# Pooled convolution of the first and last x tile as nine full-width products, with the spreading matrices loaded as int8

### What is the reference?

```python
def _L0_tok_ref(x, conv_w, conv_b):          # x: 128 images, 64x64, 128 channels
    y = conv_general_dilated(x, conv_w, (1, 1), [(1, 1), (1, 1)],      # 3x3, each channel by itself
                             dimension_numbers=('NHWC', 'HWIO', 'NHWC'), feature_group_count=C) + conv_b
    y = reduce_window(y, 0.0, add, (1, 8, 8, 1), (1, 8, 8, 1), 'VALID') / 64     # 8x8 mean pooling
    return y.reshape(b, -1, C)                                         # 64 tokens an image

h = _L0_tok_ref(x, conv_w, conv_b)
h = concatenate([broadcast(cls_tok), h], axis=1)                       # 65 tokens
h = h + _L0_attn_ref(_layernorm(h), W_proj, W_filt)   # three stages: FFT filter over tokens, times a projection
h = h + _L0_ffn_ref(_layernorm(h), Wg, W1, ...)       # layer norm, all 8 experts of 512 hidden units (gelu),
                                                      # the best 2 weighted, layer norm of x + combined
return h
```

### Which lines change?

For tiles 0 and 7 the 18 products of the two halves become nine, each with a 128x128 matrix (`whole`) that covers all 128 windows, written to 128 contiguous columns; the semaphore between the halves goes. The other six tiles keep their products. Nine matrices more don't stay in SBUF: `spread` holds either the nine of tiles 0 and 7 or the ones of tiles 1 to 6. Both sets are loaded at the start as one int8 array (9 x 128 + 1472 columns, 328 KB) into the space of two experts' first weights; ScalarE (ACT) casts the first set to float32 before tile 0, and the second after the convolution of tile 0. The first-weight load of expert 6, and what stands behind it in its queue, waits for the second cast. After the convolution of tile 6 the nine matrices are loaded once more, as float32 (576 KB), for tile 7. The schedule's numbers change with it.

```diff
@@ constants @@
     spread = [np.kron(np.kron(images, along_rows[a]), along_cols[b, 8 if (a, b) == (1, 1) else n])
               for a in range(3) for b, _, n in COL_TERMS]
+    both = (down, np.eye(NWIN), up)
+    whole = [np.einsum("pq,hjk->hpjqk", np.kron(np.eye(IMG), both[a]), both[b].reshape(2, HALF, NWIN)).reshape(P, P)
+             for a in range(3) for b in range(3)]
...
-        "spread": np.concatenate(spread, 1).astype(np.float32),
+        "spread": np.concatenate(whole + spread, 1).astype(np.int8),
+        "whole": np.concatenate(whole, 1).astype(np.float32),
@@ stage_graph @@
+    put("DMA", 2500, 0, "load_whole", after=[("conv", TILES - 2, 0)])
...
+    for n in range(2):
+        put("ACT", (1300, 1700)[n], (-11, 0)[n], "spread_cast", 0, n,
+            [("load_spread", 0, 0), ("conv", 0, 0) if n else None])
...
-            put("PE", 4100 if nt == 1 else 2500, w, "conv", t, 0,
-                [("terms", t, TERM_OPS - 1), old("pooled", g - 2), ("load_mixer", 0, 0)])
+            put("PE", 2100 if nt == 1 else 2500, w, "conv", t, 0,
+                [("terms", t, TERM_OPS - 1), old("pooled", g - 2),
+                 ("spread_cast", 0, 0 if t == 0 else 1), ("load_whole", 0, 0) if t == TILES - 1 else None])
@@ buffers and loads @@
+        pair_cols = spread_d.shape[1] - TERMS * P
+        spread = sb("spread_sb", [P, pair_cols])
...
+        spread_8 = w1_stage[:, SPREAD_HOME:NE, :].rearrange("p e n -> p (e n)").bitcast(mybir.dt.int8)\
+            [:, 0:spread_d.shape[1]]
...
-        mixer_w = [(dft[:, :, :], dft_d.rearrange("p (a b) -> p a b", a=2)),
-                   (idft[:, :, :], idft_d.rearrange("p (a b) -> p a b", a=2)), (spread[:, :], spread_d),
+        mixer_w = [(spread_8, spread_d), (dft[:, :, :], dft_d.rearrange("p (a b) -> p a b", a=2)),
+                   (idft[:, :, :], idft_d.rearrange("p (a b) -> p a b", a=2)),
@@ sync @@
             for e in range(NE):
+                if e == SPREAD_HOME:
+                    eng.wait_ge(S["spread_cast"], 2)
                 eng.dma_start(w1_stage[:, e, :], w1[:, e, :]).then_inc(w1_loaded[e], 16)
...
+            eng.wait_ge(S["conv_summed"], TILES - 1)
+            eng.dma_start(spread[:, 0:TERMS * P], whole_d).then_inc(S["spread_loaded"], 16)
@@ convolve @@
                 eng.wait_ge(S["terms_ready"], TERM_OPS * (t + 1))
-                if t == 0:
-                    eng.wait_ge(S["mixer_loaded"], MIXER_W)
+                if t < 2:
+                    eng.wait_ge(S["spread_cast"], t + 1)
+                if t == TILES - 1:
+                    eng.wait_ge(S["spread_loaded"], 32)
                 wait(eng, S["pooled_ready"], g - 1)
+                if plain(g):
+                    o = bank[CONV_BANK][:, g % 2 * N:g % 2 * N + P]
+                    for n in range(TERMS):
+                        last = mm(o, terms[:, n, :], spread[:, n * P:(n + 1) * P], n == 0, n == TERMS - 1)
+                    last.then_inc(S["conv_summed"], 1)
+                    return
...
@@ scalar @@
+                if stage == "spread_cast":
+                    lo, n = ((0, TERMS * P), (TERMS * P, pair_cols))[k]
+                    eng.wait_ge(S["spread_loaded"], 16)
+                    wait(eng, S["conv_summed"], k)
+                    act(spread[:, 0:n], spread_8[:, lo:lo + n]).then_inc(S["spread_cast"], 1)
```

More of the change, by code:

```diff
@@ L45 @@
 FFN1_COLS = 256
+SPREAD_HOME = NE - 2
 F32 = mybir.dt.float32
@@ L185, in stage_graph @@
         if t == 0:
-            put("DMA", 3800, 0, "load_mixer")
+            put("DMA", 1000, 0, "load_spread")
+            put("DMA", 2000, 0, "load_mixer")
         if t == 2:
             for e in range(NE):
-                put("DMA", 1700, 0, "load_w", 0, e)
+                put("DMA", 1700, 0, "load_w", 0, e, [("spread_cast", 0, 1) if e == SPREAD_HOME else None])
+    put("DMA", 2500, 0, "load_whole", after=[("conv", TILES - 2, 0)])
     first = -20
@@ L387, in build @@
 def build(nc, x, cls_row, cls_col_d, conv_w, conv_b, w_proj, w_filt, w_gate, w1, b1, w2, b2_blocks,
-          ln_g, ln_b, out_g, out_b, ident_d, centre_d, dft_d, idft_d, pe_mats_d, iota_d, spread_d, out):
+          ln_g, ln_b, out_g, out_b, ident_d, centre_d, dft_d, idft_d, pe_mats_d, iota_d, spread_d, whole_d, out):
     ctx = ExitStack()
@@ L422, in build @@
         coef_all = sb("coef_all", [P, TERMS, CH])
-        spread = sb("spread_sb", [P, spread_d.shape[1]])
+        pair_cols = spread_d.shape[1] - TERMS * P
+        spread = sb("spread_sb", [P, pair_cols])
         terms = sb("terms", [P, TERMS, CH])
@@ L512, in build @@
         CLS_FFN2_BANK = FFN2_BANK[0]
-        S = {n: sem(n) for n in """consts_loaded mixer_loaded out_w_loaded fills coef_steps
-            rows_added cols_added whole_added terms_ready half_summed conv_summed diag_ready coef_spread coef_ready
+        S = {n: sem(n) for n in """consts_loaded spread_loaded spread_cast mixer_loaded out_w_loaded fills coef_steps
+            rows_added cols_added whole_added terms_ready conv_summed diag_ready coef_spread coef_ready
             pooled_ready pooled_transposed h0_ready norm_steps projected proj_copied
@@ L546, in build @@
                  (ln_gc[:, :], ln_g), (ln_bc[:, :], ln_b)]
-        mixer_w = [(dft[:, :, :], dft_d.rearrange("p (a b) -> p a b", a=2)),
-                   (idft[:, :, :], idft_d.rearrange("p (a b) -> p a b", a=2)), (spread[:, :], spread_d),
+        mixer_w = [(spread_8, spread_d), (dft[:, :, :], dft_d.rearrange("p (a b) -> p a b", a=2)),
+                   (idft[:, :, :], idft_d.rearrange("p (a b) -> p a b", a=2)),
                    (b2s[:, :, :], b2_blocks), (b1s[:, :, :], b1)]
         out_w = [(out_gr[:, :], out_g.partition_broadcast(P)), (out_br[:, :], out_b.partition_broadcast(P))]
-        CONSTS, MIXER_W, OUT_W = 16 * len(consts + small), 16 * len(mixer_w), 16 * len(out_w)
+        CONSTS, MIXER_W, OUT_W = 16 * len(consts + small), 16 * (len(mixer_w) - 1), 16 * len(out_w)
         windows = x.rearrange("b (i r) (j m) c -> (b i) r j (m c)", r=POOL, m=POOL)
@@ L583, in _ @@
             load_tile(0)
-            for dst, src in mixer_w:
-                eng.dma_start(dst, src).then_inc(S["mixer_loaded"], 16)
+            for n, (dst, src) in enumerate(mixer_w):
+                eng.dma_start(dst, src).then_inc(S["mixer_loaded" if n else "spread_loaded"], 16)
             for t in (1, 2):
@@ L752, in convolve @@
                 eng.wait_ge(S["terms_ready"], TERM_OPS * (t + 1))
-                if t == 0:
-                    eng.wait_ge(S["mixer_loaded"], MIXER_W)
+                if t < 2:
+                    eng.wait_ge(S["spread_cast"], t + 1)
+                if t == TILES - 1:
+                    eng.wait_ge(S["spread_loaded"], 32)
                 wait(eng, S["pooled_ready"], g - 1)
-                o = bank[CONV_BANK][:, g % 2 * N:g % 2 * N + nt * P].rearrange("p (m j) -> p m j", j=NWIN)
[L757 to L777, removed]
@@ new lines, in convolve @@
+                if plain(g):
[4 more added lines that the diff above has]
+                    return
+                o = bank[CONV_BANK][:, g % 2 * N:g % 2 * N + nt * P].rearrange("p (m j) -> p m j", j=NWIN)
+                h, at = t - GROUP_START[g], 0
+                pieces = []
@@ new lines, in convolve @@
+                for a in range(3):
+                    for b, lo, width in COL_TERMS:
+                        size = NWIN if (a, b) == (1, 1) else width
+                        pieces.append((a, b, lo, width, size, at))
+                        at += BLOCKS * size
+                pieces.sort(key=lambda piece: piece[0:2] != (1, 1))
+                for a, b, lo, width, size, at in pieces:
+                    m = spread[:, at:at + BLOCKS * size].rearrange("p (m j) -> p m j", j=size)
+                    first = (a, b) == (1, 1) and h == 0
+                    j0 = h * HALF - lo
+                    j1 = j0 + (NWIN if first else width)
+                    j0, j1, cut = max(j0, 0), min(j1, NWIN), max(-j0, 0)
+                    last = mm(o[:, :, j0:j1], terms[:, 3 * a + b, :], m[:, :, cut:cut + j1 - j0], first,
+                              h == 1 and (a, b) == (2, 2))
```

### Where does the old version spend its time?

The page is one execution under the profiler, slowest core; times in us unless marked ns, Lnnn a source line. Parts: engine busy times, 40 slices in busy tenths (PEclk is TensorE's granted clock), DMA queues, the critical chain, the costliest instruction groups (busy, mean ns, idle before and its releaser), DMA issues.

```text
span 271.8 us, 4786 instructions; the slowest of 8 cores (268.6 to 271.8 us)
## 1 busy us (share of the span) xinstructions
PE 226.3 (83%) x1695; PEld 206.9 (76%) x1695; DVE 177.3 (65%) x482; ACT 109.9 (40%) x307; POOL 93.6 (34%) x122
## 2 busy tenths in 40 slices
PE   0059859999799899299999974999999899999960
PEld 0026858899698787188989964989999789999950
DVE  0055992899995888889998789999783413413000
ACT  0025001103567520135554437445352655587750
POOL 0001970003689643510322177033115212133533
PEclk9999975999979999779999999999998599999995
DMA  3999999999797960059799029930000010000000
GB/s 76 220 315 281 355 309 315 333 238 302 186 345 260 262 235 12 0 151 274 268 244 306 1 64 226 248 104 0 1 2 0 0 23 0 2 0 2 0 21 10
DMA packets 15783, 40.70 MB, mean 150 GB/s; under 512 B 3056, under 2 KB 5136, under 8 KB 15760
## 3 DMA queue, kind: packets, MB, share of 16 engines
q1 hardware_dynamic: 12752, 37.69, 47.5%
q10 hardware_dynamic: 3008, 2.71, 4.0%
HBM read 39.86 MB, written 0.53 MB: 149 GB/s over the span
## 4 chain that ended last, share of the span: by engine, by line
PE 53%; DVE 17%; POOL 9%; DMA 6%; issue 5%; ACT 5%; ACTq 4%; POOLq 0%; DVEq 0%
PE bank L699 52%; DVE xb L1157 6%; DMA xb<-in_x 6%; POOL acc L685 3%; DVE xb L1175 3%; ACT hid L901 3%; POOL w_lo L665 2%; ACTq L930 2%; POOL cls_hid L661 2%; POOL rstd L608 2%; ACTq L557 2%; DVE xb L1186 1%; DVE prod L1266 1%; DVE terms L1203 1%; ACT scaled L901 1%
## 5 line engine op out<-in xcount | busy, mean ns | idle before, releaser
L901 ACT ACTIVATE hid<-bank,b1s 128x256 f32<-128x256 f32 (+2 forms) x160 | 57.1, 433 | 48.6 <-PE bank L699 46.2
L699 PE MATMUL bank<-w2s,hid 128*128 128x128 f32 x512 | 66.6, 279 | 1.0 <-ACT scaled L901 0.7
L699 PEld LDWEIGHTS bank<-w2s,hid 128*128 128x128 f32 x512 | 62.0, 194 | 2.1 <-issue 1.2
L685 POOL TENSOR_TENSOR acc<-acc,scaled 128x256 f32<-128x256 f32 (+1 forms) x40 | 29.7, 744 | 82.9 <-ACT scaled L901 81.9
L1157 DVE TENSOR_TENSOR xb<-xb 128x1024 f32<-128x1024 f32 x40 | 50.5, 1287 | 3.0 <-DMA xb<-in_x 2.9
L699 PE MATMUL bank<-spread_sb,terms 128*128 128x128 f32 (+5 forms) x180 | 30.0, 333 | 5.8 <-DVE terms L1203 5.7
L699 PEld LDWEIGHTS bank<-spread_sb,terms 128*128 128x128 f32 (+1 forms) x180 | 28.0, 235 | 7.6 <-DVE terms L1203 6.9
L699 PE MATMUL bank<-xn_hi,w_hi 128*128 128x256 f32 x96 | 31.4, 327 | 1.4 <-DVE xn_lo L1292 0.8
L1175 DVE TENSOR_TENSOR xb<-xb 128x384 f32<-128x384 f32 (+2 forms) x32 | 29.8, 930 | 0.7
L699 PE MATMUL bank<-xn_lo,w_hi 128*128 128x256 f32 x96 | 27.7, 288 | 0.0
L699 PE MATMUL bank<-xn_hi,w_lo 128*128 128x256 f32 x96 | 27.6, 288 | 0.0
(11 more groups left out here) (129 smaller groups left out, 315.1 us busy)
## 6 DMA issues: line engine op xcount, KB each, us to landing
xb<-in_x SPq DMA_DIRECT2D x48, 512.0 KB, 11.0
xb<-in_x SPq DMA_DIRECT2D x24, 256.0 KB, 9.8
xb<-in_x ACTq DMA_DIRECT2D x8, 256.0 KB, 14.7
w_stage<-in_w SPq DMA_DIRECT2D x8, 256.0 KB, 13.9
w2s<-in_w SPq DMA_DIRECT2D x8, 256.0 KB, 14.3
spread_sb<-in_spread SPq DMA_DIRECT2D x1, 736.0 KB, 15.6
out_dram<-ot ACTq DMA_DIRECT2D x6, 64.0 KB, 3.3
hid<-in_w_proj SPq DMA_DIRECT2D x1, 256.0 KB, 4.9
```

The lines of the kernel that those rows point to most:

```text
L685: eng.tensor_tensor(acc[:, g % 2, 0:nt], acc[:, g % 2, 0:nt], scaled[:, k % 2, 0:nt, :], ALU.add)\
L699: return nc.tensor.matmul(o, lhsT, rhs, start=start, stop=stop)
L901: return nc.scalar.activation(o, i, f, **kw)
```

### How fast was the old version?

| what | value |
|---|---|
| time, median of 3 runs | 276.94 us (276.16 to 277.38) |
| time of the profiled execution | 273.81 us |
| its span on the slowest core | 271.8 us (all cores 268.6 to 271.8) |
| PE / DVE / ACT / POOL busy | 226.3 / 177.3 / 109.9 / 93.6 us |
| products with `spread_sb`, all 8 tiles | 180 matmul records, 30.0 us busy |
| load of `spread_sb` | 736 KB, landed 15.6 us after its issue |

### Faster or slower?

The edit saved 2.6% of the run time.

| | before | after |
|---|---|---|
| time, median | 276.55 us (274.27 to 277.38, 4 runs) | 268.78 us (268.70 to 269.26, 4 runs) |
| ratio, 95% interval | | 0.9735 [0.9675, 0.9796] |
| profiled execution | 273.81 us, spans 268.6 to 271.8 | 268.70 us, spans 261.9 to 266.7 |
| mean granted clock, median of each die | 0.938, 0.942 | 0.963, 0.960 |

The change takes 7.8 us, 2.65%, where 4.9 us were forecast.

A forecast was written before the change was run, and what follows sets the result against it. TensorE was taken to set the pace in the first and last tiles' convolutions. Last tile 3.1 plus first tile 2.3 minus 0.5 for the second cast gives 4.9 us: 276.94 becomes 272.0 us, range 268.5 to 276.2.

The forecast's parts named there:

- Half the records, half the time: First and last convolutions: 18 of 36 records go, saving 3.9 us in the first tile, about 3.1 in the last.
- with its slower clock: Last tile's convolution: 18 records at 130 ns take 2.3 us, with the slower clock rather 2.7; about 3.1 us saved.
- How much of the first tile's gain arrives: Behind the first convolution: half to two thirds of 3.9 us, 2.3 us, since DVE, POOL and DMA set much there.
- The costs: Two ACT casts, some 1.5 and 1.9 us: first in ACT's idle stretch, second competing with group 0's mixer, charged 0.5 us.
- The late load: Before tile 7's convolution: its 576 KB move while the DMA share is 0.01, off the path.
- The lighter early queue: Loads at the start: 408 KB less, 1.3 us at 309 GB/s, worth little.
- The named risk, a reordered schedule: Fixed schedule: an engine waits behind the second cast or late load; some 6 us lost gives 278 us; slower 0.11.

The follow-up runs named there:

- the column split: Changed kernel with each of tile 7's nine products split into two of 64 output columns, over all 128 partitions: 273.64 us, ratio 0.9906 [0.9875, 0.9938].
- the row split: Changed kernel with each of tile 7's nine products split into two of 64 partitions, over the full 128 columns: 275.43 us, ratio 0.9978 [0.9947, 1.0009].

### Why was the prediction right, and what it undersized?

The forecast was 272.0 us, between 268.5 and 276.2, and faster with a chance of 0.75. The kernel went from 276.55 to 268.78 us, ratio 0.9735 [0.9675, 0.9796]: the right side, in the range but at its edge, with 7.8 us gained where 4.9 were forecast.

**The main cause.** The convolutions of the first and the last tile no longer use half-sized products (64 of 128 partitions, most of them 64 or 80 columns wide). That halves the number of products. It also keeps TensorE's granted clock at 1.00 (2.4 GHz), where it used to fall to 0.50 (1.2 GHz): on all eight cores in the last tile, on five of them in the first. For the last tile the runs separate the two. The section around it reaches from ScalarE's copy of the pooled sums of group 3 (tiles 5 and 6) to its copy of the projection of group 4 (tile 7). In the mean over the cores it took 42.0 us before and 38.0 us after (37.9 us in the changed kernel with the old order of work, so the order plays no part here). With the halves put back into the changed kernel it took 43.8 us. With the nine full-sized products done twice over, 18 of them in the same place, the clock stayed at 1.00 and it took 40.0 us, the length of nine more products (4.29 against 2.27 us). So of the 4.0 us gained there, 2.0 belong to the number of products, and the other 2.0 appear only with small ones. With the halves put back into the changed kernel, where TensorE stands idle for 1.4 us ahead of them and the clock falls earlier, the part of the small products is 3.8 us: 2.5 us inside the convolution (6.8 against 4.3 us) and 1.3 us in the work behind it, and in those windows the granted clock is 0.50. For the first tile no run separates the number from the clock.

**Half the records, half the time: right on the slowest core, undersized elsewhere.** A float32 product leaves two matmul records in the trace. The prediction took the first tile from 7.9 to 4.0 us at an unchanged 221 ns a record, which was measured at a granted clock of 0.54. On the slowest core after, whose clock was 0.56 there, it took 3.80 us; on the five cores that kept 1.00 it took 2.27 us, and over the cores it went from 7.0 to 2.8 us. For the last tile the prediction took 5.83 to 2.7 us; measured 2.27 us, at 126 ns a record.

**The step that failed: the clock was taken as a property of the place.** The prediction priced the last tile "with its slower clock" and expected nothing behind the convolution. The slower clock was an effect of the products themselves. Before, on core 2, TensorE was busy 3.00 and 2.94 us of 3.00 while the clock went from 1.00 to 0.72 and then 0.50, and it stayed low to about 218 us, 7 us behind the end of the convolution. The Trainium skill, in "TensorE: Matmul & The Clock Gate", Part 1, "What's actually happening", ties the 1.2 GHz state to an idle TensorE. The trace does not agree for this fall: there was no idle stretch ahead of it, and the changed kernel, busy only 1.66 to 2.21 us of each 3.00 there, kept 1.00. The measurement decides. The last tile so gave 4.0 us where 3.1 were forecast.

**How much of the first tile's gain arrives: undersized.** The prediction let 2.3 of 3.9 us through, since VectorE (DVE), GpSimd and full DMA queues would set much of the stretch behind it. All of it arrived: the copy of the first tile's pooled sums came 3.7 us earlier, and the pooling of group 1 (tiles 1 and 2) 4.7 us earlier (84.7 to 80.0 us). DVE was not a limit right behind the convolution, it was waiting for it (4.90 us idle before, 1.29 after). With the old first convolution in the kernel with the new order and the new last tile, this section took 7.7 us more than after, with the clock at 0.50 for 10 to 14 us and DVE nearly without work.

**The costs: small, as forecast.** The casts took 1.18 and 1.42 us, forecast as 1.5 and 1.9. The first lay in ACT's idle stretch. The second stood ahead of the copy that DVE waited for: from the copy of the first tile's pooled sums to DVE's first operation on them it now takes 1.98 us, and took 1.36 us before, where 0.5 us were charged. The late load landed in 4.0 us, issued at 180.2 us for a convolution at 204.7 us. The lighter early queue, priced at little, gave nothing: the first convolution began at 36.5 us before and 37.0 us after, in the mean.

**The named risk, a reordered schedule: real, and smaller than feared.** The stretch from the pooling of group 1 to that of group 3 took 95.7 and 95.9 us in both kernels with the old order and 97.3 to 97.4 us in the seven with the new one, whatever their convolutions: the new order costs 1.5 us there. The sum of the prediction had no term for it. With the old products kept, the new order alone made the kernel slower by more, ratio 1.0165 [1.0091, 1.0239], as the last convolution then took 6.5 to 6.9 us for 4.9 to 5.8, and the stretch up to the pooling of group 1 grew by 2.9 us. The changed kernel in the old order took 268.27 us in a single run, so nothing speaks for the order as a part of the gain. The traces suggest how it costs the 1.5 us: group 1's mixer goes ahead of tile 3's row additions, its experts' input is ready 8.6 us earlier than before (116.7 to 108.1 us), and by the pooling of group 2, which needs those rows, 3.2 us are left. That link was not tried by itself.

**The sum by sections** (mean core, profiled executions): first tile -4.7, order +1.6, last tile -4.0, rest +0.4, together -6.8 us. The +0.4 us stays open. The timed medians differ by 7.8 us; the profiled execution of before took 273.81 us, less than its median.

### What carries over to other kernels?

Where the granted clock is low, look at the shapes of the products that ran as it fell, before taking it as given: a change of shape can win more than the products' own time, and part of it in the work behind. Ask of a "limiting" engine behind the change whether it is busy or waiting for the very thing that gets shorter. When stage lengths in a static schedule change, run the new code with the old order once: here the new order cost 1.5 us of one stretch, which the old one gives back.

### What did the runs show of the hardware that was not expected?

- A busy TensorE lost its clock. In the changed kernel's last tile, 18 products with half the rows (128 columns) and 18 with half the columns (128 rows) both brought it from 1.00 to 0.50 in the convolution, on all eight cores; 18 full ones kept 1.00. Which property of a small product does it, and why both cuts do, stays open.
- The clock is paid for behind the small products as well: with the old halves as the last tile it stayed at 0.50 for 5 to 9 us behind them, also with TensorE busy 2.72 and 2.92 us of 3.00.
- Half a product costs as much as a whole one here. In the last tile the records of full products, of half the rows and of half the columns alike start 112 ns apart at a granted clock of 1.00. At 0.50 both halves start 213 ns apart, and so do full products in the first tile (medians over all cores).
- For the first tile the clock fell on some cores with full products too, behind an idle TensorE. After the change, the five cores with 2.9 to 3.2 us idle ahead of the convolution kept the clock (2.27 us), and the three with 3.8 to 4.5 us took 3.3 to 3.8 us. The length of the idle stretch doesn't settle it: with the same nine products there, one core of the kernel with the column split had the clock at 0.50 behind 2.77 us, and one of the kernel with the row split kept it behind 3.74 us:

```profile
37.03 4.21 PE L721 MATMUL bank<-spread_sb,terms 128*128 128x128 f32 x18 [2.77 <-DVE terms L1241]
34.21 2.27 PE L721 MATMUL bank<-spread_sb,terms 128*128 128x128 f32 x18 [3.74 <-DVE terms L1244]
```
